# Attention with a mixture of experts: values matmuls of a head group issued in two places instead of four

**Profiler page.** The page is one execution under the profiler, slowest core; times in us unless marked ns, Lnnn a source line. Parts: engine busy times, 40 slices in busy tenths (PEclk is TensorE's granted clock), DMA queues, the critical chain, the costliest instruction groups (busy, mean ns, idle before and its releaser), DMA issues. The chain is left out here.

```text
span 834.5 us, 16060 instructions
## 1 busy us (share of the span) xinstructions
PE 718.0 (86%) x4873; PEld 520.4 (62%) x4873; DVE 574.7 (69%) x1605; ACT 525.8 (63%) x1078; POOL 479.5 (57%) x677
## 2 busy tenths in 40 slices
PE   4899999999999999999997688889999999987700
PEld 1566665655656656566664465688788888876600
DVE  2777777777777776767772666758878778775536
ACT  1176756666566667576665576438788787876504
POOL 5265645655555546564544755552788788887520
PEclk8699999999999999999998989999999999999955
DMA  3412214225242061421601700082576675665343
GB/s 107 94 34 73 56 31 129 57 78 95 50 119 64 19 152 35 122 57 31 141 1 58 245 15 1 13 301 77 139 185 156 170 183 152 172 178 145 70 114 101
DMA packets 52902, 83.86 MB, mean 100 GB/s; under 512 B 10561, under 2 KB 35009, under 8 KB 47841
## 3 DMA queue, kind: packets, MB, share of 16 engines
q1 hardware_dynamic: 38160, 42.58, 19.7%
q0 software_dynamic: 14672, 40.43, 18.3%
HBM read 51.51 MB, written 18.90 MB: 84 GB/s over the span
## 5 line engine op out<-in xcount | busy, mean ns | idle before, releaser
L600 ACT ACTIVATE pexp<-ps 128x512 f32<-128x512 f32 (+1 forms) x384 | 194.1, 528 | 133.2 <-PE ps L701 129.6
L819 DVE TENSOR_REDUCE rmax<-ps 128x2 f32<-128x256 f32 (+3 forms) x256 | 207.8, 820 | 85.6 <-PE ps L688 81.7
L577 POOL TENSOR_SCALAR_AFFINE_SELECT pexp<-pexp 128x256 f32<-128x256 f32 x256 | 98.1, 407 | 174.1 <-ACT pexp L600 170.9
L701 PE MATMUL ps<-qk,km 128*128 128x512 f32 (+3 forms) x512 | 177.4, 392 | 1.6 <-ACT pexp L600 1.5
L684 PE MATMUL ps<-km,qk 128*128 128x128 f32 (+3 forms) x512 | 133.6, 343 | 7.3 <-DVE rmax L819 4.6
L701 PEld LDWEIGHTS ps<-qk,km 128*128 128x128 f32 x512 | 89.5, 193 | 78.1 <-ACT pexp L600 61.8
L1565 DVE TENSOR_TENSOR hl<-h,hh 128x256 fp32r<-128x256 f32 (+1 forms) x180 | 90.2, 517 | 33.9 <-ACT hh L1193 31.3
L1104 POOL DMA_INDIRECT accd<-early_sb,idx x58 | 96.1, 1656 | 28.7 <-issue 15.9
L684 PEld LDWEIGHTS ps<-km,qk 128*128 128x128 f32 x512 | 88.3, 195 | 21.5 <-DVE rmax L819 9.0
L715 PE MATMUL ps<-pexp,vaug 128*32 128x512 f32 (+3 forms) x1024 | 95.7, 448 | 2.4 <-POOL pexp L577 2.4
L1094 POOL DMA_INDIRECT xg<-xd,idx x58 | 60.7, 1046 | 33.1 <-DVE idx L1540 17.3
(11 more groups left out here) (228 smaller groups left out, 1580.3 us busy)
## 6 DMA issues: line engine op xcount, KB each, us to landing
qk<-den SPq DMA_DIRECT2D x96, 128.0 KB, 2.4
wd<-w_own SPq DMA_DIRECT2D x8, 1024.0 KB, 6.7
w_stage<-w SPq DMA_DIRECT2D x18, 256.0 KB, 6.2
xq<-xT SPq DMA_DIRECT2D x8, 256.0 KB, 3.2
xv<-xT SPq DMA_DIRECT2D x8, 256.0 KB, 2.9
xres<-xr SPq DMA_DIRECT2D x8, 256.0 KB, 2.9
xd<-xn SPq DMA_DIRECT2D x8, 256.0 KB, 4.3
accd<-early_sb SPq DMA_DIRECT2D x8, 256.0 KB, 3.6
```

Of the source, the lines that this page charges most:

```text
L577: nc.gpsimd.affine_select(out=blk, in_=blk, compare_op=ALU.is_ge, fill=0.0, base=0, pattern=[[0, 2], [1, P]], channel_multiplier=-1).then_ ...
L600: nc.scalar.activation(pexp[:, g % 2, u, first:first + width], ps[:, 3 + k, 0:width], ACT.Exp, scale=SCALE).then_inc(b_exp, 1)
L701: last = nc.tensor.matmul(ps[:, 3 + k, at:at + S - P * i], km[:, g, u, P * i:P * (i + 1)], qk[:, g, P * i:S], start=(at == 0), stop=True, ...
L819: nc.vector.tensor_reduce(rmax[:, g % 2, i, 2 * jp:2 * jp + 2], scores, AX.X, ALU.max).then_inc(a_max, 1)
```

**Timings so far.**

- median of 3 runs: 837.13 us (834.17 to 840.73)
- profiled execution, own time: 836.36 us
- its span: 834.5 us
- busy over the span: TensorE, VectorE, ScalarE, GpSimd: 718.0, 574.7, 525.8, 479.5 us
- busy in 50 us of attention (210 to 260 us): TensorE, VectorE, ScalarE, GpSimd: 47.77, 35.74, 31.76, 26.14 us
- granted TensorE clock in that stretch: 1.00
- values matmuls (L715): x1024, 95.7 us busy, first at 56.0 us, last at 459.6 us

**Task.**

```python
q = split_heads(x @ Wq.T); k = split_heads(x @ Wk.T); v = split_heads(x @ Wv.T)   # 8 x 16 heads x 512 x 8
q, k = _apply_rope(q, cos, sin), _apply_rope(k, cos, sin)
scores = jnp.einsum('bhqd,bhkd->bhqk', q, k) / jnp.sqrt(jnp.float32(D_K))
scores = jnp.where(causal, scores, jnp.float32(-1000000000.0))
probs = jax.nn.softmax(scores, axis=-1)
attn = jnp.einsum('bhqk,bhkd->bhqd', probs, v)
...
x = _layernorm(x + attn @ Wo.T)
x = _layernorm(x + ffn(x))      # 8 experts, top-k over all tokens, and a shared one
```

**Patch.** The four values blocks of a group stood one behind each step of the next group: block u behind step u. Now step 0 has none, block 0 comes behind step 1, blocks 1, 2 and 3 in one burst behind step 2, and step 3 has none. Number, shapes and order of the values matmuls stay the same, and the last group of all, issued after the bodies, is not touched.

```diff
+VALUES_AT = ((), (0,), (1, 2, 3), ())
...
-                    if g > 0 and has(t, 0):
-                        values(t, g - 1, u)
-                    if g == 0 and has(t, -1):
-                        values(t - 1, NG - 1, u)
+                    for i in VALUES_AT[u]:
+                        if g > 0 and has(t, 0):
+                            values(t, g - 1, i)
+                        if g == 0 and has(t, -1):
+                            values(t - 1, NG - 1, i)
```

**Outcome.** The edit cost 0.89% of the run time.

The kernel took 844.53 us (median of 15 runs, 840.16 to 848.73) against 836.39 us before (15 runs): ratio 1.0089, 95% interval 1.0067 to 1.011, 8.1 us slower. The profiled execution has a span of 843.9 us.

The account below looks back on a forecast made before the run. The prediction took TensorE, in issue order and almost never idle in attention, as the bound. From 837 us it took 20 saved and added 10 for uncovered steps, about 828 us, range 819 to 839.

Parts of the forecast that it names:

- The saving: TensorE in attention: two fewer separate values places per group, each 0.30 to 0.35 us, save 19 to 22 us over 31 groups.
- the charge for uncovered steps: Steps 0 and 3 of each group: score steps without values behind them cost 0.3 us per group, 9 to 10 us.
- The strongest rival: Attention groups: uneven load makes TensorE wait 0.6 us twice each, 37 us in all, 854 us; slower by over 1%: 0.11.

**Why the prediction was wrong.**

The prediction was 828 us with a range of 819 to 839; the kernel took 844.53 us, 0.9% slower than before where 1% faster was forecast.

**The main cause.** Block 0 of the values left step 0 of each group. There it had covered latency: small stages on one PSUM bank go from TensorE through VectorE, ScalarE or GpSimd and back, and TensorE waits for them. The longer waits ate the saving, and behind three of them TensorE's clock fell to half, which is most of the net loss. With the burst of blocks 1 to 3 kept and block 0 alone put back behind step 0, the kernel took 828.71 us against 838.28 for the kernel before in the same job (ratio 0.9897, 0.9866 to 0.9928); with step 0 emptied and no burst of three it took 848.05 us (ratio 1.0151, 1.0088 to 1.0213). The waits got longer at the transpose of the normalised row (1.04 to 2.24 us in a steady body), at the second projection (none to 1.1 us) and at the first output transpose (none to 0.5 us); with block 0 put back they were 1.04, 0.3 and none. The output projection waits too (none to 0.4 us), with block 0 put back as well, so that part has another cause, which stays open.

**The saving, right in kind, a little large.** The prediction valued a separate place for values at 0.30 to 0.35 us, by what it takes to go from full-width to 32-column matmuls and back, 19 to 22 us in all. A body is one batch row, from one transpose of the normalised row to the next. Counting the waits over 0.3 us, a steady body waited 1.43 us before and 4.23 after, 2.80 more, and was 0.88 us longer (55.53 against 54.65); so 1.9 us were saved, 0.48 per group, an estimate of 15 us over 31 groups. With block 0 put back the waits in a body are 2.4 us and the body 53.13 us, so 1.5 + 0.9 = 2.4 us or 0.6 per group. The trace has a cost at each change between full-width and 32-column matmuls: about 0.21 us going in (a score step ahead of a values block holds TensorE for 0.30 us, and the prediction's rows give 0.09 for one of its size without values behind it), and the burst of three blocks holds TensorE for 1.43 us where they took 1.70 us apart. The Trainium skill, "TensorEngine Tiling (Array Packing)", section "Key Properties", says that a change of tiling mode drains TensorE. The trace agrees in that each change costs time; it doesn't show a drain as such.

**The step that failed: the charge for uncovered steps.** It was 0.3 us per group, 9 to 10 us, and it was taken from the one wait seen in a stretch without values, for an exponential. That wait hardly exists in steady attention: 0.7 us before and 0.6 after, over 340 us. What grew were the waits for the small stages: 2.8 us per body, 0.7 per group, more than twice the charge. The largest was there to be seen in the profile before, 6.1 us in five times for the normalised row, and the prediction has no term for it; the others were hidden under block 0. Over all of attention (40 to 470 us) the listed waits grew from 20.4 to 36.3 us, so they ate all of the saving. With the waits filled, not shortened, and the clock kept up, the kernel was level with the kernel before (838.3 against 836.88 us, ratio 1.0009, 0.9983 to 1.0035).

**What was missing altogether: the clock.** TensorE was granted half its clock (0.50, 1.2 GHz) for some microseconds behind three of the waits of 2.2 to 2.5 us, and behind none of the 1.0 to 1.5 us before. With matmuls of no use filling part of the wait these drops went and the kernel took 838.3 us, 6.2 us less than the changed kernel (each from its own job, the kernel before at 836.88 and 836.39). Body by body, the three drops cost 1.6, 1.6 and 1.4 us (57.17 against 55.55, 55.99 against 54.38, 51.92 against 50.54); the stretch behind the bodies, where the changed kernel ran a further while at half clock, took 33.67 us against 31.61. The runs of the changed kernel say the same: the two fastest, 840.16 and 840.37 us, have a mean granted clock of 0.945, the slowest, 848.73 us, one of 0.932. Together, as an estimate: 15 us saved, 16 us more waits and 6 to 7 us of clock make 7 to 8 us, and 8.1 were measured. The Trainium skill, "TensorE: Matmul & The Clock Gate", section "What's actually happening", has it that "the default state is throttled, and activity releases the throttle". The run with filler agrees: 1.00 where it had been 0.50. What decides whether the clock falls behind a given wait was not found.

**The strongest rival** was that the uneven load makes TensorE wait 0.6 us for exponentials twice in each group, 854 us. The kernel did get slower by waits in the emptied steps, but for other stages than the exponentials and only in some steps.

**The stage itself.** Moving the transpose of the normalised row one place later, past the last scores of its step and the first of the next, and the logits with it, made the changed kernel 827.47 us and the kernel before 827.06 us. With that wait out of the way the two arrangements take the same time: in the changed one, saving and remaining waits (projection and output transposes, and new ones of up to 1.1 us for maxima) cancel. Why they cancel so exactly was not taken apart further, and how much of the 8 us is this stage's own and how much the projection's was only read from the trace.

**What to carry to other kernels.**

Before work is moved out of a place on an engine that looks always busy, ask which chain through other engines runs while it executes: list that engine's waits that exist now and the ones that are just hidden, and add the length of the removed work to each. In a pipeline with fixed chains, what counts is whether work lies between a chain's start and the wait at its end. Where in between seems to matter little: with step 0 empty, the last block behind the third or the fourth step of the group left the wait at 2.24 or 2.26 us. Bundling is a gain only if the covering piece stays; here the bundle with block 0 left in step 0 gained 1%. A wait on TensorE can cost more than itself: here three of 2.2 to 2.5 us each cost a further 1.4 to 1.6 us at half clock.

**What was unexpected of the hardware.**

- In the changed kernel the granted clock fell to 0.50 after idle stretches of 2.24 to 2.45 us, but not after every one: at 246.07 us, behind 2.24 us, and at 133.48 us, behind 2.70 us, it stayed at 1.00. With block 0 back in step 0 it fell once after a wait of 1.73 us, at 358 us.
- Six float32 128x128 matmuls that compute nothing of use (recorded as twelve, 1.56 us in a body) made the changed program 6 us faster (844.53 to 838.3; against its own runs of the kernel before, from a ratio of 1.0089 to 1.0009).
